# Channel norm after the scan split between the scan block and one merged conv-output and QKV block

**Profile.** How to read it: one execution, slowest core, us unless ns; L and a number is a source line. 1 busy time by engine, 2 the same in 40 slices (tenths; PEclk the granted TensorE clock), 3 DMA queues, 4 the chain that set the end, 5 groups by cost and what they waited for, 6 DMA issues and landing times. The chain is left out here.

```text
span 2884.5 us, 32999 instructions
## 1 busy us (share of the span) xinstructions
PE 2266.9 (79%) x8803; PEld 801.2 (28%) x8803; DVE 2114.8 (73%) x2874; ACT 1339.7 (46%) x1866; POOL 1406.6 (49%) x714
## 2 busy tenths in 40 slices
PE   3676666666666666656576799999999879999999
PEld 1111111111111111111133123322333236766766
DVE  4999999999999999999555788787878652221212
ACT  3445444544454444445455167676767532212121
POOL 3999999999999999999721100000000020000000
PEclk9666757767776766777688599999999979999999
DMA  4544544454455444544314411321312340000000
GB/s 120 173 149 159 179 157 150 161 182 157 140 167 175 164 141 162 173 161 147 117 51 104 54 24 25 42 29 24 46 24 31 61 107 6 6 6 6 6 6 11
DMA packets 97109, 274.03 MB, mean 95 GB/s; under 512 B 16958, under 2 KB 22657, under 8 KB 96897
## 3 DMA queue, kind: packets, MB, share of 16 engines
q1 hardware_dynamic: 92858, 271.89, 33.4%
q10 hardware_dynamic: 4078, 0.19, 0.1%
HBM read 226.55 MB, written 41.22 MB: 93 GB/s over the span
## 5 line engine op out<-in xcount | busy, mean ns | idle before, releaser
L607 POOL TENSOR_TENSOR hs<-hs,c_rep 128x1024 f32<-128x1024 f32 x384 | 897.4, 2355 | 81.1 <-DVE hs L703 51.5
L451 PE MATMUL psU<-b_stack,b_sel 96*128 96x512 bf16 x640 | 310.9, 498 | 451.1 <-DVE hs L703 448.7
L1595 DVE TENSOR_REDUCE mx<-ps 128x1 f32<-128x512 f32 x864 | 539.4, 683 | 115.4 <-PE ps L1434 110.3
L1570 ACT ACTIVATE P<-ps 128x512 f32<-128x512 f32 x768 | 417.7, 599 | 247.1 <-PE ps L1446 223.0
L653 DVE TENSOR_TENSOR psU<-psU,dtu_rep 128x512 f32<-128x512 f32 x640 | 431.3, 679 | 26.8 <-DMA dtu_rep<-dt_rows 10.9
L419 PE MATMUL psY<-hs,state_sel 128*32 128x512 f32 x1572 | 425.9, 904 | 13.8 <-POOL hs L607 8.9
L547 ACT ACTIVATE decay<-dt_rep,a_neg 128x1024 f32<-128x1024 f32 x320 | 360.5, 1140 | 158.4 <-DVE hs L703 134.6
L703 DVE TENSOR_TENSOR_SCAN hs<-decay,hs,psU 128x512 f32<-128x512 f32 x320 | 408.0, 1275 | 2.3
L703 DVE TENSOR_TENSOR_SCAN hs<-decay,psU 128x512 f32<-128x512 f32 x320 | 388.2, 1213 | 0.0
L1434 PE MATMUL ps<-ks,qs 96*128 96x512 bf16 x864 | 344.7, 403 | 34.4 <-DMA ks<-qk_parts 23.8
L451 PEld LDWEIGHTS psU<-b_stack,b_sel 96*128 96x128 bf16 x640 | 62.7, 100 | 975.8 <-DVE hs L703 876.2
(11 more groups left out here) (226 smaller groups left out, 2377.5 us busy)
## 6 DMA issues: line engine op xcount, KB each, us to landing
c_rep<-bc_rows SPq DMA_DIRECT2D x132, 512.0 KB, 4.9
dt_rep<-dt_rows SPq DMA_DIRECT2D x99, 512.0 KB, 4.7
dtu_rep<-dt_rows SPq DMA_DIRECT2D x99, 512.0 KB, 6.3
b_rep<-bc_rows SPq DMA_DIRECT2D x33, 512.0 KB, 6.1
dt_rows<-dt SPq DMA_DIRECT2D x33, 384.0 KB, 3.3
dt_rows<-soft SPq DMA_DIRECT2D x33, 384.0 KB, 3.4
qs<-qk_parts SPq DMA_DIRECT2D x90, 128.0 KB, 6.6
ks<-qk_parts SPq DMA_DIRECT2D x90, 128.0 KB, 7.2
```

The lines of the kernel that those rows point to most:

```text
L451: pe.matmul(psU[:, q % UR, :], s.b_sel[:, r, nq, :], b_stack[:, p, CH * pos:CH * pos + CH], start=True, stop=True).then_inc(b_spread, 1)
L607: pool.tensor_tensor(h, h, c_rep[:, nq, :], ALU.mult).then_inc(hc_ready, 1)
L1570: nc.scalar.activation(P[:, kt % 2, head, :], ps2[:, bank, :], ACT.Exp).then_inc(exp_done, 1)
L1595: v.reduce_max(mx[:, slot, u:u + 1], ps1[:, (slot * MAXES + u) % R, :], AX.X).then_inc(max_done, 1)
```

**Old kernel.**

| what | value |
|---|---|
| time, median of 3 runs | 2889.63 us (2884.96 to 2896.66) |
| time of the profiled execution | 2886.54 us, span 2884.5 us |
| busy over the span | PE 79%, DVE 73%, ACT 46%, POOL 49% |
| `conv_out` block, first to last | 1398.8 to 1447.5 us |
| `qkv` block, first work to that of attention | 1447.5 to 1579.0 us |
| its loop, first weight load to last ACT copy | 1463.7 to 1566.8 us |
| idle of DVE before attention's first reduction | 20.8 us |
| in 1447.5 to 1540 us | PE busy 77.6 of 92.5 us, granted clock 0.88; DVE 50.8, ACT 52.9, POOL 22.1 us; DMA share 0.23 |

**Task.**

```python
    x = x + _L0_conv_ref(_gn(x), ...)            # the scan; it ends with the four lines below
        y = _cross_merge(ys, H, W).reshape(B, D, H, W)
        yc = (yc - mu) * jax.lax.rsqrt(var + LN_EPS) * ln_weight + ln_bias   # mu, var over the channels
        y = jnp.transpose(yc, (0, 3, 1, 2)).astype(x.dtype)
        return jax.nn.gelu(y, approximate=False)
    t = _to_tokens(x)
    t = t + _L1_attn_ref(_ln_t(t), ...)          # norm over channels, then:
        qkv = x @ qkv_w.T + qkv_b                # 576 columns: q, k, v of 12 heads of 16
        attn = jnp.einsum('bhnd,bhmd->bhnm', q * scale, k) + bias[None]
        attn = jax.nn.softmax(attn, axis=-1)
        out = jnp.einsum('bhnm,bhmd->bhnd', attn, v)
    t = t + _L1_ffn_ref(_ln_t(t), ...)
```

**Patch.** The two blocks between scan and attention become one, `mid`, and a part of the norm after the scan moves into the scan block:

- At the end of the scan block six norm steps (`NORMED_IN_SCAN` = 3 batches of two) run in place on Y, two matmuls for each mean and each variance. Their work tiles and PSUM tiles are those of the scan.
- `mid` applies Gelu to batches 0 to 2, adds x, does the first two norm steps of batch 0 and enters the loop. The norm of batch 3 after the scan, and its Gelu, are done in the loop.
- The loop has 24 groups of 128 rows of q and k for 512 positions in place of 16 of 96 rows for 1024. The third bf16 part is made by POOL instead of DVE. Stages of a norm step are put 2 to 5 groups behind the group at which the step is launched.
- Projection weights, q and k biases and bias corners are transposed ahead of the loop. The stack of attention's batch 0 is loaded from group 8 of the loop on, after a wait for the stores of the first six. V has 16 columns for a head instead of 32.
- The table with the bias is copied in DRAM in the prepare block. Attention fills a tile of its own with zeros and ones.

```diff
+                tail_mean(2)
+                tail_variance(0)
+                last_sums(2)
+                tail_mean(3)
+                tail_variance(1)
+                last_sums(3)
+                for m in range(4, TAIL_STEPS):
+                    tail_mean(m)
+                    tail_variance(m - 2)
+                tail_variance(TAIL_STEPS - 2)
+                tail_variance(TAIL_STEPS - 1)
...
+                def tail_square(m):
+                    act.wait_ge(t_centred, m + 1)
+                    if m >= DR:
+                        act.wait_ge(t_normed, m - DR + 1)
+                    nc.scalar.activation(tail_work(m), tail_rows(m), ACT.Square).then_inc(t_squared, 1)
+
+                def tail_invert(m):
+                    act.wait_ge(t_var, m + 1)
+                    d = tail_work(m)[:, 0, :]
+                    nc.scalar.activation(d, psU[0:HC, m % 2, :], ACT.Ln, bias=s.eps5[0:HC, :]).then_inc(t_log, 1)
+                    act.wait_ge(t_log, m + 1)
+                    nc.scalar.activation(d, d, ACT.Exp, scale=-0.5).then_inc(t_dev, 1)
+
+                tail_square(0)
+                tail_square(1)
+                tail_invert(0)
+                tail_square(2)
+                tail_invert(1)
+                tail_square(3)
                 read_y(NB * UNITS - 1, NB * UNITS // 2 - 1, NB - 1, UNITS - 1)
+                for m in range(4, TAIL_STEPS):
+                    tail_invert(m - 2)
+                    tail_square(m)
+                tail_invert(TAIL_STEPS - 2)
+                tail_invert(TAIL_STEPS - 1)
+                nc.scalar.preload_act_table_set("gelu_and_others")
...
+                for m in range(TAIL_STEPS + 2):
+                    if m < TAIL_STEPS:
+                        v.wait_ge(t_mean, m + 1)
+                        y = tail_rows(m)
+                        v.tensor_tensor(y, y, psP[0:HC, m % 2, :].unsqueeze(1).broadcast_to([HC, 2, CH]), ALU.subtract
+                                        ).then_inc(t_centred, 1)
+                    if m >= 2:
+                        v.wait_ge(t_dev, m - 1)
+                        v.wait_ge(t_centred, m - 1)
+                        y = tail_rows(m - 2)
+                        v.tensor_tensor(y, y, tail_work(m - 2)[:, 0, :].unsqueeze(1).broadcast_to([HC, 2, CH]), ALU.mult
+                                        ).then_inc(t_normed, 1)
...
+        SLOTS, RING, VRING, NORMS = 4, 4, 2, 4
+        MT = 2 * D // 128
+        GROUPS = 2 * MT
+        NQ = GROUPS * NB
+        V_OF = ((0, 1), (2,), (3,), (4, 5), (6,), (7,))
...
+        LAST = NB - 1
+        STEPS = [(1, 0), (1, 1), (1, 2), (1, 3), (0, 2 * LAST), (0, 2 * LAST + 1)] + [(1, c) for c in range(4, 2 * NB)]
+        LAUNCH = {(1, 2): -1, (1, 3): 2, (0, 2 * LAST): 3, (0, 2 * LAST + 1): 4}
+        LAUNCH.update({(1, c): GROUPS * (c // 2 - 1) + (2 if c % 2 else -1) for c in range(4, 2 * NB)})
+        GELU_AT = GROUPS * (LAST - 2) + 4
+        MEAN, VAR, CENTRE, SCALE, SQUARE, INVERT, SUM = 3, 5, 2, 4, 3, 4, 3
...
+        def at_slot(g, lag, do):
+
+            for n, step in enumerate(STEPS):
+                if LAUNCH.get(step) == g - lag:
+                    do(n, *step)
...
+                def load_x(b):
+                    sp.dma_start(raw[:, b % 2, :, :], w.x[b].rearrange("(f p) h w -> p f (h w)", p=HC)).then_inc(x_in[b % 2], 16)
+
+                def load_stack(hg, j):
+                    for stack, qk, part in ((s.qs, 0, Q_PARTS[j]), (s.ks, 1, K_PARTS[j])):
+                        sp.dma_start(stack[DH * j:DH * j + DH, hg, :, :], head_rows(s, 0, qk, part, hg)
+                                     ).then_inc(s.stack_in[hg], 16)
+
...
                 for i in range(NQ):
-                    b, qk, f = i // 4, i // 2 % 2, i % 2
+                    b, x = i // GROUPS, i % GROUPS
+                    c, m = x // MT, x % MT
...
-                    sp.dma_start(s.qk_dram[b, qk, :, HC * f:HC * f + HC, :].rearrange("a p l -> p a l"),
+                    sp.wait_ge(hi_ready, i + 1)
+                    sp.dma_start(s.qk_dram[b, :, 128 * m:128 * m + 128, CH * c:CH * c + CH].rearrange("a p l -> p a l"),
                                  parts[:, i % SLOTS, :, :]).then_inc(stored[i % SLOTS], 16)
...
+                    at = i - (GROUPS + 2)
+                    if at == 0:
+                        for k in range(SLOTS):
+                            sp.wait_ge(stored[k], 16 * len(range(k, GROUPS, SLOTS)))
+                    if 0 <= at < 9:
+                        for j in (2 * (at % 3), 2 * (at % 3) + 1):
+                            load_stack(at // 3, j)
+                for k in range(SLOTS):
+                    sp.wait_ge(stored[k], 16 * len(range(k, NQ, SLOTS)))
                 sp.wait_ge(corner_in, 4 * QPART * 16)
...
+                for i in range(NQ):
+                    at_slot(i, SUM, add_squares)
+                    at_slot(i, 0, add_halves)
+                    if i:
+                        low_part(i - 1)
+                low_part(NQ - 1)
...
+                    for x in range(GROUPS):
+                        i = b * GROUPS + x
+                        c, m = x // MT, x % MT
+                        at_slot(i, MEAN, mean)
+                        at_slot(i, VAR, variance)
+                        if x % MT == 0:
+                            pe.wait_ge(normed, STEPS.index((1, 2 * b + c)) + 1)
+                        if i == RING - 1:
+                            pe.wait_ge(corner_taken, 1)
                         if i >= RING:
                             pe.wait_ge(q_taken, i - RING + 1)
                         for h in range(2):
-                            t = pe.matmul(ps_w[0:HC, i % RING, :], w_qkv[:, h, D * qk + HC * f:D * qk + HC * f + HC],
-                                          s.Z[:, b, h, CH * c:CH * c + CH], start=(h == 0), stop=(h == 1))
+                            t = pe.matmul(ps_w[:, i % RING, :], w_qkv[:, h, 128 * m:128 * m + 128],
+                                          Z[:, b % 2, h, CH * c:CH * c + CH], start=(h == 0), stop=(h == 1))
                         t.then_inc(q_proj, 1)
-
-                        if nv >= VRING:
-                            pe.wait_ge(v_taken, nv - VRING + 1)
-                        for h in range(2):
-                            t = pe.matmul(ps_v[:, nv % VRING, 0:D], s.Z[:, b, h, 128 * j:128 * j + 128],
-                                          w_qkv[:, h, 2 * D:3 * D], start=(h == 0), stop=(h == 1))
-                        t.then_inc(v_proj, 1)
-                        nv += 1
-                pe.wait_ge(q_taken, 8 * NB)
...
+                def gelu(b):
+                    if b == LAST:
+                        act.wait_ge(normed, STEPS.index((0, 2 * b + 1)) + 1)
+                    for f in range(2):
+                        nc.scalar.activation(s.Y[:, b, f, :], s.Y[:, b, f, :], ACT.Gelu,
+                                             bias=s.cols[:, COL_LNB + f:COL_LNB + f + 1],
+                                             scale=s.cols[:, COL_LNW + f:COL_LNW + f + 1]).then_inc(gelu_done, 1)
...
+                for b in range(LAST):
+                    gelu(b)
                 nc.scalar.preload_act_table_set("natural_log_exp_and_others")
-                for stage in (square, invert):
-                    for c in range(2):
-                        stage(c)
+                square(0, 1, 0)
+                square(1, 1, 1)
+                act.wait_ge(p_turned, 1)
+                nc.scalar.copy(s.w_proj[:, 0:2, :], ps_v[:, 0, 0:2 * D].rearrange("p (g d) -> p g d", g=2))
+                nc.scalar.copy(s.w_proj[:, 2, :], ps_v[:, 1, 0:D])
+                nc.scalar.copy(qb[:], ps_v[:, 1, D:D + MT]).then_inc(p_taken, 1)
+                invert(0, 1, 0)
+                invert(1, 1, 1)
+                act.wait_ge(own_v, 2)
                 for i in range(NQ):
-                    b, qk, f = i // 4, i // 2 % 2, i % 2
-                    norm_step(i, square, invert)
-                    act.wait_ge(own_v, 1)
+                    b, x = i // GROUPS, i % GROUPS
+                    m = x % MT
+                    at_slot(i, SQUARE, square)
                     if i >= SLOTS:
                         act.wait_ge(rest_ready, i - SLOTS + 1)
-                    for c in range(2):
-                        act.wait_ge(q_proj, 2 * i + c + 1)
-                        nc.scalar.activation(val[:, i % SLOTS, CH * c:CH * c + CH], ps_w[0:HC, (2 * i + c) % RING, :], ACT.Identity,
-                                             bias=qb[:, 2 * qk + f:2 * qk + f + 1], scale=(DH ** -0.5 if qk == 0 else 1.0)
-                                             ).then_inc(q_taken, 1)
-                    act.wait_ge(q_taken, 2 * i + 2)
+                    act.wait_ge(q_proj, i + 1)
+                    nc.scalar.activation(val[:, i % SLOTS, :], ps_w[:, i % RING, :], ACT.Identity,
+                                         bias=qb[:, m:m + 1], scale=scl[:, m:m + 1]).then_inc(q_taken, 1)
...
```

(181 more changed lines are left out.)

239 lines of the change are left out of this document (100 added, 139 removed).

**Predicted.** Four serial pieces between the last scan and attention's first reduction were taken as the path, every block waiting for all engines. Gains of 16, 16 and 16 us make 48, less 3 for queued stores: 2845 us, 8 in 10 between 2828 and 2866.

**Effect.** The kernel now needs 1.0% less time.

The changed kernel takes 2860.45 us (median of 4 runs, 2853.22 to 2865.92) against 2888.56 us before (4 runs, 2884.96 to 2896.66). The ratio is 0.9897, 95% interval 0.9861 to 0.9933: about 28 us or 1% faster. The profiled execution took 2855.03 us, its span is 2853.3 us, 31.2 us less than before.

The account below looks back on a forecast made before the run.

Parts of the forecast that it names:

- Ahead of the loop: From the last scan to the QKV loop: tail ends near 1426 us, loop begins near 1448 instead of 1463.7, 16 us won.
- The loop: QKV loop: 90,112 TensorE columns take 76 us; with one stall for Gelu 87 us against 103, 16 us won.
- Behind the loop: Way into attention: transposes, corners and stack loads done inside the loop, about 12 of 28 us stay, 16 us won.
- The queue: In the QKV loop: stores queue behind attention's stack loads, 3 us taken off the gain; slower overall given 0.03.
- the way to 2915 us: QKV loop: if stack (4.7 MB) and stores (9.4 MB) all moved at 89 GB/s, loop 159 us, kernel near 2915 us.

**Why the prediction was right on the outcome and wrong on the loop.**

**Main cause.** The kernel became about 28 us faster because work that stood alone between blocks now runs under other work. Two pieces are shown by undoing them. With the six norm steps put back behind the scan block, the stretch from the last scan to the merged block grew from 29.8 to 42.3 us, so their overlap with the scan's drain is worth 12.5 us (one more block boundary included). With attention's first stack loaded after the loop instead of inside it, the way from the loop to attention's first reduction grew from 6.2 to 21.2 us and the loop fell from 107.7 to 102.7 us, so hiding these loads is worth 10 us net. The whole times fit: 2868.12 and 2869.7 us. The rest of the gain is read from the traces and was not isolated: 7.6 us for the transposes and corners that no longer stand between the loop and attention (12.2 us from loop end to the next block before, 4.6 after), and some 7 us ahead of the loop for norm steps, Gelu and float32 adds that left the stretch (the loop starts 20.7 us earlier; 12.5 of it are the overlap, and 1.1 us came with an earlier end of the scan, within its scatter between runs). Together that is 38 us at attention's first reduction in the profiled execution; 6.8 us of it were lost later, inside attention.

**The direction and the size.** Forecast were 2845 us, in a range of 2828 to 2866; measured 2860.45 us. The time lies in the range, but 15 us above the likeliest case, and two of the four runs at 2865.9 us, on its edge. That it stayed inside is partly luck: in the profiled execution the loop missed by 20.7 us and attention lost 6.8 us that no term held, while the stretches ahead of the loop and behind it won 10.6 us more than forecast.

**Ahead of the loop: 16 us forecast, 20.7 us measured.** The norm steps in the scan block were expected to end near 1426 us; the merged block already starts at 1413. TensorE ran all but four of their 24 matmuls at about 1 us or less, against the 2.02 us of the old norm block, and part of them was done between the last sums of the scan. The forecast of 22 us from the block's start to the loop (Gelu of batch 0, adding x, one norm chain) was too short: it took 29.8 us. The first add of x begins only at 1421.3, 8 us after the block's start: ahead of it in DVE's queue stand four small copies for the projection weights, for whose load DVE waited 7.3 us. Whether x itself had landed earlier is not shown. The transposes of the projection and the corners stand in this stretch too.

**The loop: 16 us forecast as won, 4.6 us lost. This is the step that failed.** The forecast said that the waits of the norm steps would mostly go once they were launched ahead, and that 76 us of TensorE columns plus one stall for Gelu would make 87 us; it took 107.7. The count of columns was right, and the norm steps' waits did mostly go: TensorE waited 11.3 us for them in the loop before and 3.9 us after. The step that failed is the assumption that no wait but Gelu's would take their place, so that the columns would run at the full clock. Three other waits came, each from work that the same change moved into the loop: an x load issued after the first store, on which DVE waited for 6.6 us in its second group; the split of the bias corners in DVE's queue, five operations that held a tile of v once the x wait was gone; and the stack loads ahead of the stores, for which ACT waited 7.6 us. With the x loads ahead of the loop it took 103.0 us, with the corner split ahead as well 98.7; with the stack loads after the loop alone 102.7, without the Gelu of batch 3 alone 105.7, and with all four out 92.05 us. These four are thus worth 15.7 us together, but the Gelu's 2.0 us, the weakest of them, were in the forecast: some 14 of the 20.7 us by which it missed are the other three. The remaining 7 us were not isolated; with all four out TensorE still starts the loop at the lower of its two clocks, 1.2 GHz (3.78 us for four passes, 1.88 later) and once waits 2.9 us for a norm step.

**The clock was left out of that sum.** The forecast priced all columns at 0.84 ns, the rate of a stretch without pauses. The granted clock over the loop is 0.84, with the disturbances out 0.93, and TensorE's busy time falls with it from 91.6 to 83.9 us for the same 259 records. The forecast's 87 us were 76 busy and 11 idle; the loop had 91.6 busy and 16.1 idle, so most of the miss lies in TensorE's busy time. A wait of TensorE can thus be paid twice: 6.3 us idle, and then passes at twice their duration. The Trainium skill ("TensorE: Matmul & The Clock Gate", section "HAM oscillation — how this bites in real kernels") describes TensorE being throttled again during a wait for data and starting cold after it; the trace agrees (1.65 us for four passes after the wait, 0.81 us later).

**Behind the loop: 16 us forecast, 21.9 us measured.** The mechanism was right, the remainder mis-sized: 12 us were left for the last store and the first scores, and it took 6.2.

**The queue, forecast as 3 us, and as the way to end slower.** The stack loads were expected to queue with the loop's stores for 3 us, or, if all of it moved at 89 GB/s, to hold the loop until 159 us. They did queue, and cost 5.0 us of loop. In the last 40 us of the loop the traffic was 209 GB/s at a DMA share of 0.96, so the way to 2915 us was far off: the 89 GB/s had been read in attention's first reductions before the change, where only these loads were in flight.

**What no term held: attention became 6.8 us longer**, though the change gives it less to load at its start. See the last section.

**What to carry to other kernels.**

Work that is moved out of a gap into a loop can cost more by the wait that it brings into an engine's queue than by its busy time: look in the profile for what follows it on the same engine. Here a load that is issued only behind the loop's first store, and five small operations, each held up a tile of v, and moving both in front of the loop gave back 9 us of it. When a loop is priced by TensorE's columns, take the granted clock of a loop with the same kind of pauses, not that of its smoothest part.

**What the runs showed of the hardware that was not expected.**

**The way back to the start of a loop on DVE.** Attention's batch loop has a pause on DVE each time it comes round, put down to "issue". Timeline of DVE before:

```profile
1841.33 4.28 DVE L1595 TENSOR_REDUCE mx<-ps 128x1 f32<-128x512 f32 x7 [2.35 <-issue]
```

After, with the work of TensorE that follows:

```profile
1805.61 4.28 DVE L1732 TENSOR_REDUCE mx<-ps 128x1 f32<-128x512 f32 x7 [4.71 <-issue]
1806.36 0.39 PE L1571 MATMUL ps<-ks,qs 96*128 96x512 bf16 x1 [3.90 <-DVE mx L1732]
...
1807.91 0.63 PE L1583 MATMUL ps<-qs,ks 99*128 99x512 bf16 x1
```

And with the norm steps in a block of their own:

```profile
1819.67 4.28 DVE L1731 TENSOR_REDUCE mx<-ps 128x1 f32<-128x512 f32 x7 [2.51 <-issue]
```

DVE's code for this loop is the same in all of them. The pause is 2.3 to 2.5 us in two kernels (attention 661.6 and 663.3 us) and 4.5 to 5.1 us in the six others (667.6 to 670.0 us). With 38 us won at attention's first reduction, the lead fell by 3.7 us at the first such point and by 3.1 at the second, and nowhere else in attention. TensorE also runs a few matmuls at 0.63 instead of 0.38 us after the longer pause; it does so after the pause of 2.51 us too, and not after that of 2.35. The new code of attention is not the cause of the longer pause: it is the same in the changed kernel and in the one with the norm steps in a block of their own. The Trainium skill ("Runtime: NRT & Kernel Launch", section "Instruction fetch mechanics") says that a taken branch whose target is outside the pages held forces a fetch before execution goes on. Pauses of two sizes for the same code, changed by what lies ahead of it in the program, fit this; that the place of the code is the cause was not tested.

**DVE beside POOL.** The subtract of 128x512 takes 0.69 us as a rule and 2.89 us where two POOL operations overlap it. Timeline after:

```profile
1475.90 1.27 POOL L1149 TENSOR_TENSOR norm_work<-Y 96x512 f32<-96x512 f32 x1
1475.93 2.89 DVE L1376 TENSOR_TENSOR qrest<-val,qparts 128x512 f32<-128x512 f32 x1 [1.55 <-ACT qparts L1295]
...
1477.13 1.15 POOL L1158 TENSOR_TENSOR qparts<-qrest,qparts 128x512 bf16<-128x512 f32 x1
```

The DVE operation ends 0.5 us after the second POOL operation, as if the second had gone ahead of it as well. The Trainium skill ("SBUF — State Buffer", section "SBUF: two separate sides") states that the port pair which DVE and GpSimd share is locked for a whole instruction by whichever starts first, a DVE operation with two SBUF inputs or a GpSimd operation that reads SBUF, and that the other is blocked; the trace agrees for this subtract, which starts 0.03 us after the first POOL operation. What this costs the loop was not measured by itself.
